# A fused attention and mixture-of-experts layer on 8 cores: the weight bound from a Gram product, rotation tables in two transfers, a mask by product, six experts in two token parts, and new order lists

## The chip, the cores and the metric

The kernel runs on the eight cores of one Trainium2 chip. Every core takes one sequence of the batch (512 tokens of 128 features) and holds all weights; no data passes between cores. The time of a run is that of the slowest core, in microseconds (us). Engines: PE is TensorE, ACT is ScalarE, DVE is VectorE, POOL is GpSimd; SP issues the transfers.

## The reference

```
x = x + attention(layernorm(x))      # 16 query heads, 4 key heads, width 8, rotary, causal
x = x + experts(layernorm(x))        # 16 experts, the 4 best of each token, inner width 128

logits = x @ router_w + router_b
scores = softmax of the 4 largest logits, 0 for the other experts
gu   = x @ gate_up_proj + gate_up_bias                 # for every expert
gate = min(gu[..., ::2], 7);  up = clip(gu[..., 1::2], -7, 7)
act  = (up + 1) * gate * sigmoid(1.702 * gate)
out  = sum over experts of scores * (act @ down_proj + down_bias)
```

Shapes: x 8x512x128, gate_up_proj 16x128x256, down_proj 16x128x128, all float32.

## The kernel before

Each engine runs a list of jobs that is written out by hand (TENSOR_ORDER, SCALAR_ORDER, VECTOR_ORDER, POOL_ORDER). Engines are coupled by semaphores only, so a job that waits holds up all that stands behind it in its own list. A name is a job with its indices: `M.3.5` on PE is one bank of score maxima, `M.3.5` on DVE its reduction.

**Start.** Halves B (tokens 256 to 511) and A (0 to 255) are normalised (st, av, pw, xn), transposed (xt, xc), and multiplied with the query and key weights (q, r, k, v). DVE rotates them with the tables in `con` (qc, qs, qa for queries, kc, ka for keys) and splits the result into three bf16 parts. PE spreads the parts by 0/1 matrices into `Ks` (K) and `Qs` (pr), through copies on ACT (Kl, pr) and DVE (Kh). `idle` jobs are products of zeros that nobody reads.

**Attention.** Token tiles are taken in the order 3, 2, 1, 0. For each tile and each pair of key heads (groups 0 to 7) PE computes scores with a causal mask (M, 44 banks), DVE reduces them to negative maxima (L922) and cuts them in bf16 parts (cut), PE turns these (T), ACT writes them into the free rows of `Qs` (mT). Then PE computes scores less their maxima (S, 40 products), ACT takes exponentials (E), GpSimd zeroes the upper triangle of the diagonal tiles (sel, 16 of them), PE multiplies with the values (V). The output goes through oT, on, onT, y, x1 (residual), x2n, x2 (the normalised expert input) and lg (router logits), tile by tile; cs and rt make the routing weights.

**Weight scale.** Expert weights are scaled by one factor and split in fp16 parts gu_hi (GpSimd, hi) and gu_lo (DVE, lo). The factor comes from a bound on the weights: ACT sums their absolute values per partition in four passes (ws, L731), DVE and PE take the largest (wm, flip, wtop, spread, wsc).

**Experts.** For each of 16 experts PE makes gate and up products (G, U: three fp16 products each), ACT applies a clipping Relu to both (RG L780, RU L789), GpSimd clips the up side from above (MN, L417), ACT applies the activation (GL), DVE multiplies both sides (AC, L1002), PE makes the down product (D), and DVE adds it with its routing weight (AD, L1014). The first four experts are done in three token parts (tiles 3 and 2, tile 1, tile 0), so that they can begin before the last tiles' inputs exist. The lines that the change and the prediction touch are the start jobs, L545 (S), L402 (sel), L617 (G, U), L731, L780, L789, L417, L1002 and L1014.

## Time and profile before

| | us |
|---|---|
| median of 3 runs (112.31 to 113.19) | 113.02 |
| the profiled execution | 112.75 |
| its span, slowest core (core 5) | 111.1 |
| spans of the eight cores | 109.8 to 111.1 |
| busy: PE, DVE, ACT, POOL | 100.7, 89.2, 83.7, 58.6 |

The span runs from the first to the last instruction of a core; 1.65 us of the profiled execution lie around it. Busy PE time counts the whole pipeline time of its products, so a busy PE may still have slack between products. Where a row says "xN", N instructions in a row were merged, and its length runs from the first start to the last end.

### The profile page before, as it was taken

Reading aid. Unit: us, or ns where it says so; the run is one execution under the profiler, and the core shown is the slowest. Engines: PE = TensorE matmul, PEld = TensorE weight load, DVE = VectorE, ACT = ScalarE, POOL = GpSimd, SP = SyncE. Lnnn points to the kernel's source line nnn. Section 1 sums busy time; section 2 is a strip of 40 time slices with the busy share of each in tenths; the row PEclk is TensorE's granted clock in tenths of the full one; section 3 lists DMA queues with packets and bytes.
Section 4 is the critical chain, followed back from the end, with each engine's and each line's share of the span. In section 5 each row is a group of like instructions: output and inputs, shape, how many; then the busy total and the mean of one; then the engine's idle time right before and its main releaser. Section 6 shows DMA issues by size and latency. Waiting matters only on the chain.

```text
span 111.1 us, 2236 instructions; the slowest of 8 cores (109.8 to 111.1 us)
## 1 busy us (share of the span) xinstructions
PE 100.7 (91%) x750; PEld 63.0 (57%) x750; DVE 89.2 (80%) x262; ACT 83.7 (75%) x173; POOL 58.6 (53%) x70
## 2 busy tenths in 40 slices
PE   4957979999999999999899998889999999999840
PEld 1335747775546364535436576655886676685630
DVE  0667589999899779915977888687899998899980
ACT  4012365897799898999966599999998999998600
POOL 6960000000044529999995721099996696884600
...
DMA packets 2604, 5.74 MB, mean 52 GB/s; under 512 B 656, under 2 KB 2080, under 8 KB 2336
## 3 DMA queue, kind: packets, MB, share of 16 engines
...
q8 instruction: 6, 0.10, 0.4%
...
HBM read 5.33 MB, written 0.26 MB: 50 GB/s over the span
## 4 chain that ended last, share of the span: by engine, by line
PE 54%; DVE 26%; ACT 8%; issue 6%; DMA 2%; POOL 1%; DVEq 0%; POOLq 0%; ACTq 0%
PE ps_s L617 11%; DVE negmax L922 9%; PE ps_s L545 7%; PE ps_o L559 7%; DVE acc L1014 5%; PE ps_m L670 4%; DVE acts L1002 3%; PE ps_m L519 3%; PE ps_x L670 3%; ACT glu L780 3%; PE ps_o L625 3%; ACT low L789 2%; DMA X<-x 2%; PE ps_m L517 2%; PE ps_o L670 2%
## 5 line engine op out<-in xcount | busy, mean ns | idle before, releaser
L417 POOL TENSOR_SCALAR low<-low 128x512 f32<-128x512 f32 x16 | 24.6, 1540 | 10.2 <-ACT low L789 9.4
L402 POOL TENSOR_SCALAR_AFFINE_SELECT probs<-probs 128x512 f32<-128x512 f32 x16 | 9.9, 636 | 28.4 <-ACT probs L745 28.4
L617 PE MATMUL ps_s<-x2hl,gu_hi 128*128 128x512 f16 (+2 forms) x96 | 21.0, 309 | 0.7 <-ACT low L789 0.2
L745 ACT ACTIVATE probs<-ps_s 128x512 f32<-128x512 f32 x40 | 21.0, 614 | 0.8 <-PE ps_s L545 0.5
L922 DVE TENSOR_REDUCE negmax<-ps_m 128x1 f32<-128x512 f32 (+3 forms) x30 | 18.0, 633 | 1.3 <-PE ps_m L519 1.3
L789 ACT ACTIVATE low<-ps_s,up_b,w_neg 128x512 f32<-128x512 f32 (+2 forms) x24 | 15.5, 652 | 0.7 <-PE ps_s L617 0.4
L780 ACT ACTIVATE glu<-ps_s,gate_b,w_neg 128x512 f32<-128x512 f32 (+2 forms) x24 | 15.2, 649 | 0.5 <-PE ps_s L617 0.5
L617 PE MATMUL ps_s<-x2hl,gu_lo 128*128 128x512 f16 (+2 forms) x48 | 14.5, 308 | 0.0
L1002 DVE SCALAR_TENSOR_TENSOR acts<-low,glu 128x512 f32<-128x512 f32 x16 | 12.8, 808 | 1.2 <-ACT glu L794 1.2
L392 POOL TENSOR_SCALAR gu_hi<-gu_s,w_scale 128x512 f16<-128x512 f32 x8 | 13.4, 1677 | 0.2
L545 PE MATMUL ps_s<-Qs,Ks 128*128 128x512 bf16 x40 | 13.5, 381 | 0.0
L794 ACT ACTIVATE glu<-glu,limit 128x512 f32<-128x512 f32 x16 | 11.3, 713 | 0.1
L617 PEld LDWEIGHTS ps_s<-x2hl,gu_hi 128*128 128x128 f16 x96 | 8.5, 100 | 4.8 <-ACT low L789 1.3
L559 PE MATMUL ps_o<-probs,Vs 128*32 128x512 f32 x80 | 10.6, 601 | 0.0
L519 PE MATMUL ps_m<-Ks,Qs 128*128 128x128 bf16 (+3 forms) x44 | 10.6, 298 | 0.0
L1014 DVE SCALAR_TENSOR_TENSOR acc<-ps_m,rt,acc 128x128 f32<-128x128 f32 x32 | 8.9, 339 | 0.7 <-PE ps_m L670 0.7
L670 PEld LDWEIGHTS ps_m<-dn_s,acts 128*128 128x128 f32 x64 | 8.2, 191 | 1.5 <-issue 0.5
L922 DVE TENSOR_REDUCE negmax<-ps_s 128x1 f32<-128x512 f32 (+3 forms) x14 | 8.9, 635 | 0.0
L670 PE MATMUL ps_m<-dn_s,acts 128*128 128x128 f32 x64 | 8.6, 278 | 0.0
L517 PE MATMUL ps_m<-mask,ident_bf 128*128 128x128 bf16 (+2 forms) x30 | 7.4, 246 | 0.5 <-ACT Qs L724 0.5
L625 PE MATMUL ps_o<-still 128*128 128x256 bf16 x44 | 7.4, 296 | 0.0
L914 DVE SCALAR_TENSOR_TENSOR gu_lo<-gu_s,w_scale,gu_hi 128x512 f16<-128x512 f32 x8 | 6.8, 845 | 0.0
...
## 6 DMA issues: line engine op xcount, KB each, us to landing
gu_s<-gate_up SPq DMA_DIRECT2D x1, 2048.0 KB, 14.4
...
con<-consts SPq DMA_DIRECT2D x1, 640.5 KB, 6.6
...
```

Of the source, the lines that this page charges most:

```text
L417: pool.first(g.tensor_scalar(low[:, e % RING], low[:, e % RING], 2 * LIMIT, None, ALU.min)).then_inc(clip_done, 1)
L519: last = pe.first(mm(bank[:, k, :], Qs[:, kk, heads * (b // 2) + k, cols(i)], Ks[:, half, kk, 0:w], start=False, stop=True, skip_group_che ...
L545: pe.first(mm(ps_s[:, s % SCORE_BANKS, :], Ks[:, half, kk, cols(j)], Qs[:, kk, :, cols(i)], start=True, stop=True)).then_inc(sc_mm, 1)
L559: last = pe.first(mm(ps_o[OW * k:OW * k + OW, :], Vs[:, j, k, :], probs[:, slot(t, j), k // 2, k % 2, :], start=(j == 0), stop=(j == i)))
L617: last = pe.first(mm(bank[:, at], w[:, e, which, :], x2hl[:, xp, at], start=(k == 0), stop=(k == 2)))
L670: last = pe.first(mm(down_bank[e % 4][:, cols(i)], acts[:, e % RING, cols(i)], dn_s[:, e, :], start=True, stop=True))
L745: act.first(a.activation(probs[:, slot(t, j), kk, half, :], ps_s[:, s % SCORE_BANKS, :], ACT.Exp)).then_inc(exp_done, 1)
L780: act.first(a.activation(glu[:, e % RING, at], ps_s[:, e % 2, at], ACT.Relu, bias=gate_b[:, e:e + 1], scale=w_neg[:])).then_inc(relu_done, 1)
L789: act.first(a.activation(low[:, e % RING, at], ps_s[:, 2 + e % 2, at], ACT.Relu, bias=up_b[:, e:e + 1], scale=w_neg[:])).then_inc(low_done, 1)
L922: dve.first(v.tensor_reduce(negmax[:, n, half, h0:h0 + heads], max_bank[c % MAX_BANKS][:, 0:heads * w].rearrange("p (h k) -> p h k", h=heads),
L1002: dve.first(v.scalar_tensor_tensor(out=acts[:, e % RING], in0=low[:, e % RING], scalar=LIMIT + 1.0, in1=glu[:, e % RING], op0=ALU.subtract ...
L1014: last = dve.first(v.scalar_tensor_tensor(out=y_out[:, i, :] if e == E - 1 else acc[:, t, :], in0=down_bank[e % 4][:, cols(i)], scalar=rt[ ...
```

## The change

- The weight bound: the four absolute sums on ACT go. PE multiplies the upper halves of the float32 weights (read as bf16, a step of four bytes) with themselves, 32 products of 128x128 that add up in one bank (gr.0 to gr.3). DVE takes the largest entry of each row (wm), then as before flip, wtop, spread; the square root is taken on GpSimd by a power of one half (root).
- The tables: `con` now holds the key tables and half B's query tables (769 columns), `con_a` half A's (512 columns), in a second transfer.
- The last tile's scores (groups 6 and 7) get the causal mask by a product ahead of the four diagonal S products; the four sel jobs of that tile go. GpSimd makes the mask at the start (late).
- Six experts instead of four are split, in two token parts (tiles 3 and 2, tiles 1 and 0). For these 12 parts the up side leaves PSUM on DVE (a multiply and an add, 128x256) instead of by Relu on ACT. GpSimd's clip now has two operations (max 0, min 14) for all 16 experts. The rings of `glu` and `low` grow from 4 to 6.
- `acc` and `y_out` take the place of `oT`.
- All four lists are new. Before, all 32 banks' M jobs up to M.3.7 stand ahead of S.1.1.1; now S.1.1.1 stands ahead of M.3.7, and all lo jobs stand ahead of x2n.0 (before, four of them stood behind it).

In the fences below rows are `line operation output<-inputs shape xcount`. PE at the start, before:

```order
L432 MATMUL ps_o<-still 128x512 x11
L625 MATMUL ps_o<-still 128x256 x2
L438 MATMUL ps_s<-ident,xn 128x128 x2
L444 MATMUL ps_s<-xT,w_s 128x256
L449 MATMUL ps_s<-xT,w_s 128x256
L438 MATMUL ps_s<-ident,xn 128x128 x2
L458 MATMUL ps_m<-xT,w_s 32x128 x8
L466 MATMUL ps_m<-w_s,xT 128x32 x4
L449 MATMUL ps_x<-xT,w_s 128x256
L444 MATMUL ps_x<-xT,w_s 128x256
L625 MATMUL ps_o<-still 128x256 x7
L480 MATMUL ps_s<-k_parts,selk_s 128x128 x12
```

and with the change:

```order
L452 MATMUL ps_o<-still 128x512 x11
L660 MATMUL ps_o<-still 128x256 x9
L458 MATMUL ps_s<-ident,xn 128x128 x4
L469 MATMUL ps_s<-xT,w_s 128x256
L478 MATMUL ps_m<-xT,w_s 32x128 x8
L464 MATMUL ps_s<-xT,w_s 128x256
L464 MATMUL ps_x<-xT,w_s 128x256
L469 MATMUL ps_x<-xT,w_s 128x256
L660 MATMUL ps_o<-still 128x256 x3
L486 MATMUL ps_m<-w_s,xT 128x32 x4
L660 MATMUL ps_o<-still 128x256 x6
L500 MATMUL ps_s<-k_parts,selk_s 128x128 x12
```

Seven idle products moved ahead of the first transposes, both halves' transposes stand together, and the keys (to ps_m, 32x128) come before the first full query product. DVE after the third tile's normalisation in the expert stage, before:

```order
L955 TENSOR_SCALAR x2n<-x,mv,rstd 128x128
L935 RECIPROCAL rden<-ps_m 128x16
L938 TENSOR_TENSOR on<-ps_m,rden 128x128
L974 NO_OP
L975 MATCH_REPLACE cut<-first,lg 128x24
L977 TENSOR_TENSOR chosen<-cut,lg 128x16
L914 SCALAR_TENSOR_TENSOR gu_lo<-gu_s,w_scale,gu_hi 128x512
L944 TENSOR_TENSOR x<-X,ps_m 128x128
```

and with the change:

```order
L989 TENSOR_SCALAR x2n<-x,mv,rstd 128x128
L1030 TENSOR_SCALAR low<-ps_s,w_neg,up_b 128x256
L969 RECIPROCAL rden<-ps_m 128x16
L972 TENSOR_TENSOR on<-ps_m,rden 128x128
L1030 TENSOR_SCALAR low<-ps_s,w_neg,up_b 128x256
L1008 NO_OP
L1009 MATCH_REPLACE cut<-first,lg 128x24
L1011 TENSOR_TENSOR chosen<-cut,lg 128x16
L1030 TENSOR_SCALAR low<-ps_s,w_neg,up_b 128x256 x2
L978 TENSOR_TENSOR x<-X,ps_m 128x128
```

Four of the twelve new up passes stand here, ahead of the last tile's residual, in place of one lo. The end of DVE's list, before:

```order
L1002 SCALAR_TENSOR_TENSOR acts<-low,glu 128x512
L1014 SCALAR_TENSOR_TENSOR acc<-ps_m,rt,acc 128x128 x4
L1002 SCALAR_TENSOR_TENSOR acts<-low,glu 128x512
L1014 SCALAR_TENSOR_TENSOR acc<-ps_o,rt,acc 128x128 x4
L1014 SCALAR_TENSOR_TENSOR y_out<-ps_x,rt,acc 128x128 x4
```

and with the change:

```order
L1043 SCALAR_TENSOR_TENSOR acts<-low,glu 128x512
L1055 SCALAR_TENSOR_TENSOR oT<-ps_m,rt,oT 128x128 x4
L1043 SCALAR_TENSOR_TENSOR acts<-low,glu 128x512
L1055 SCALAR_TENSOR_TENSOR oT<-ps_m,rt,oT 128x128 x4
L1055 SCALAR_TENSOR_TENSOR oT<-ps_o,rt,oT 128x128 x4
L1055 SCALAR_TENSOR_TENSOR oT<-ps_x,rt,oT 128x128 x4
```

Two additions (AD.13, AD.14) instead of one now stand between the last AC and the last AD.

The diff, cut to its core:

```diff
-TINY = 1.0e-28
+TINY = 1.0e-36
...
-CONST = {"cos_q": S, "sin_q": S, "cos_k": P, "sin_k": P, "ones_rows": 1}
+CONST = {"cos_k": P, "sin_k": P, "cos_B": S // 2, "sin_B": S // 2, "ones_rows": 1}
+CONST_A = {"cos_A": S // 2, "sin_A": S // 2}
...
-idle.0.2 xt.B q.B r.B xt.A k v r.A q.A idle.0.7 K.0 pr.B.0 pr.B.1 K.1 M.0.0 M.0.1 M.0.2 idle.0.3 pr.B.2 pr.B.3 M.0.3 pr.B.4
...
+idle.0.2 idle.0.7 xt.B xt.A r.B k q.B q.A r.A idle.0.3 v idle.0.6 K.0 pr.B.0 pr.B.1 K.1 M.0.0 idle.0.2 M.0.1 pr.B.2 M.0.2 pr.B.3
+pr.B.4 M.0.3 pr.B.5 pr.B.6 M.0.4 pr.B.7 pr.A.0 M.0.5 M.0.6 pr.A.1 M.0.7 pr.A.2 M.1.0 pr.A.3 pr.A.4 M.1.1 M.1.2 pr.A.5 pr.A.6
+M.1.3 T.0 M.1.4 pr.A.7 idle.0.1 M.1.5 S.0.3.0 M.1.6 S.0.3.1 M.1.7 S.0.0.0 S.0.0.1 M.2.0 S.0.1.0 M.2.1 S.0.1.1 M.2.2 S.0.2.0 T.1
+S.0.2.1 M.2.3 M.2.4 M.2.5 gr.0 M.2.6 gr.1 M.2.7 S.1.3.0 M.3.0 M.3.1 gr.2 S.1.3.1 M.3.2 gr.3 M.3.3 S.1.0.0 S.1.0.1 M.3.4 flip
...
-SPLIT = 4
-PART_TILES = ((0, 1), (2,), (3,))
+SPLIT = 6
+PART_TILES = ((0, 1), (2, 3))
...
+            sp.dma_start(con_a[:], consts_a).then_inc(con_a_in, 16)
...
+            def late_keys():
+
+                pool.first(g.memset(mask_t[:].bitcast(F32), 0.0)).then_inc(pads, 1)
+                pool.wait_ge(pads, 3)
+                pool.first(g.affine_select(out=mask_t[:], in_=mask_t[:], compare_op=ALU.is_ge, fill=NEG, base=0,
+                                pattern=[[0, NG], [1, P]], channel_multiplier=-1)).then_inc(late_rdy, 1)
...
+            def weights_root():
+                pool.wait_ge(x_read[0], filled("spread"))
+                pool.first(g.tensor_tensor(w_root[:], w_square[:], half[:], ALU.pow)).then_inc(root_done, 1)
...
-                pool.wait_ge(low_done, turns(e))
-                pool.first(g.tensor_scalar(low[:, e % RING], low[:, e % RING], 2 * LIMIT, None, ALU.min)).then_inc(clip_done, 1)
...
+                if e < SPLIT:
+                    pool.wait_ge(low_part, turns(e))
+                else:
+                    pool.wait_ge(low_done, e - SPLIT + 1)
+                pool.first(g.tensor_scalar(low[:, e % RING], low[:, e % RING], 0.0, 2 * LIMIT, ALU.max, ALU.min)).then_inc(clip_done, 1)
...
+                masked = GROUPS[n][0] == NT - 1 and j == i
+                if masked:
+
+                    pe.wait_ge(late_rdy, 1)
+                    pe.first(mm(ps_s[:, s % SCORE_BANKS, :], ident_bf[:], mask_t[:], start=True, stop=False))
...
+            def gram(c):
+                pe.wait_ge(gu_in, 16)
+                if free(f"gr.{GRAM - 1}"):
+                    pe.wait_ge(x_read[0], free(f"gr.{GRAM - 1}"))
                 else:
                     pe.wait_ge(done["qs.A"], 1)
+
+                upper = gu_s[:].rearrange("p e w f -> p (e w f)").bitcast(BF16).rearrange("p (n two) -> p n two", two=2)[:, :, 1]
+                blocks = 2 * E // GRAM
+                for k in range(blocks * c, blocks * (c + 1)):
+                    last = pe.first(mm(x_bank[0][:, 0:P], upper[:, cols(k)], upper[:, cols(k)], start=(k == 0), stop=(k == 2 * E - 1)))
+                if c == GRAM - 1:
+                    last.then_inc(x_fill[0], 1)
...
-            def sum_weights(c):
-                act.wait_ge(gu_in, 16)
-
-                q = slice(4 * c, 4 * c + 4)
-                act.alone()
-                a.activation(gu_hi[:, q].rearrange("p e w f -> p (e w f)"), gu_s[:, q].rearrange("p e w f -> p (e w f)"), ACT.Abs,
-                             accum_out=w_sum[:, c:c + 1]).then_inc(sum_done, 1)
...
-                act.first(a.activation(low[:, e % RING, at], ps_s[:, 2 + e % 2, at], ACT.Relu, bias=up_b[:, e:e + 1], scale=w_neg[:])).then_inc(low_done, 1)
+                act.first(a.activation(low[:, e % RING], ps_s[:, 2 + e % 2], ACT.Relu, bias=up_b[:, e:e + 1], scale=w_neg[:])).then_inc(low_done, 1)
...
+            def weights_largest():
+                dve.wait_ge(x_fill[0], filled(f"gr.{GRAM - 1}"))
+                dve.alone()
+                dve.first(v.tensor_reduce(w_all[:], x_bank[0][:, 0:P], AX_X, ALU.max)).then_inc(x_read[0], 1)
...
+                dve.wait_ge(root_done, 1)
+                dve.first(v.tensor_scalar(w_inv[:], w_root[:], 1.0 / W_TOP, None, ALU.mult)).then_inc(inv_done, 1)
+                dve.wait_ge(inv_done, 1)
                 dve.first(v.tensor_scalar(w_neg[:], w_inv[:], -1.0 / X_TOP, None, ALU.mult)).then_inc(scale_done, 1)
-                dve.first(v.reciprocal(w_scale[:], w_inv[:])).then_inc(scale_done, 2)
...
+            def up(e, part):
+
+                dve.wait_ge(up_mm, turns(e, part))
+                dve.wait_ge(biases, 2)
+                at = TOKENS[part]
+                dve.first(v.tensor_scalar(low[:, e, at], ps_s[:, 2 + e % 2, at], w_neg[:], up_b[:, e:e + 1], ALU.mult, ALU.add)).then_inc(low_part, 1)
```

## Rows read from the trace of the kernel before

**Rows 1.** The cores: span and mean granted TensorE clock.

```profile
core 0: 109.8 us, clock 0.997
core 5: 111.1 us, clock 0.980
```

**Rows 2.** Core 5: window, length, busy PE, PEld, DVE, ACT, POOL; clock, DMA, GB/s.

```profile
9.50:11.20 1.70, 1.62 (x25) 1.42 (x26) 1.63 (x7) 0.45 (x2) 0.00 (x0) 0.98 1.17 375
11.20:14.50 3.30, 3.30 (x14) 2.04 (x14) 2.01 (x8) 1.09 (x4) 0.00 (x0) 0.50 0.95 302
63.31:76.81 13.50, 12.57 (x115) 8.97 (x113) 10.62 (x57) 13.21 (x38) 6.02 (x6) 1.00 0.01 2
76.81:108.54 31.73, 29.47 (x196) 21.77 (x193) 29.89 (x83) 26.55 (x41) 21.85 (x15) 1.00 0.01 2
```

**Rows 3.** The chain of waits: start, length, engine and line.

```profile
13.06 1.49 PE ps_o L625 x7
...
47.74 0.22 PE ps_m L519 x4
...
59.82 0.77 PE ps_o L625 x7
```

**Rows 4.** Timeline of the start on core 5: start, length, engine, line, idle before.

```profile
7.32 1.29 DVE L829 TENSOR_SCALAR xn<-X,mv,rstd 128x128 f32<-128x128 f32 x2 [0.82 <-POOL rstd L370]
...
9.31 0.42 DVE L839 TENSOR_TENSOR rope_c<-ps_s,con 128x256 f32<-128x256 f32 x1 [0.70 <-DMA con<-consts]
...
9.65 0.41 DVE L847 TENSOR_TENSOR rope_s<-ps_s,con 128x256 f32<-128x256 f32 x1
...
17.16 1.29 DVE L922 TENSOR_REDUCE negmax<-ps_m 128x1 f32<-128x512 f32 x2
```

**Rows 5.** Timeline of core 0: its first reduction of maxima.

```profile
15.86 1.29 DVE L922 TENSOR_REDUCE negmax<-ps_m 128x1 f32<-128x512 f32 x2
```

**Rows 6.** DMA issues: size, us from issue to landing.

```profile
con<-consts SPq DMA_DIRECT2D x1, 640.5 KB, 6.6
```

**Rows 7.** Groups by line over the span: busy us, mean ns, idle before.

```profile
L417 POOL TENSOR_SCALAR low<-low 128x512 f32<-128x512 f32 x16 | 24.6, 1540 | 10.2 <-ACT low L789 9.4
...
L731 ACT ACTIVATE gu_hi<-gu_s 128x1024 f16<-128x1024 f32 x4 | 4.2, 1056 | 0.0
...
L385 POOL TENSOR_SCALAR gate_b<-gub_s 128x16 f32<-128x16 f32 x1 | 0.2, 203 | 0.1
```

**Rows 8.** The same by shape: ACT's Relu of the up side.

```profile
L789 ACT ACTIVATE low<-ps_s,up_b,w_neg 128x512 f32<-128x512 f32 x12 | 9.2, 770 | 0.6 <-PE ps_s L617 0.4
L789 ACT ACTIVATE low<-ps_s,up_b,w_neg 128x128 f32<-128x128 f32 x8 | 4.1, 515 | 0.0
L789 ACT ACTIVATE low<-ps_s,up_b,w_neg 128x256 f32<-128x256 f32 x4 | 2.3, 571 | 0.1
```

**Rows 9.** Timeline of the expert stage's head on core 5.

```profile
62.73 0.40 PE L591 MATMUL ps_x<-rw_s,x2s 128*128 128x16 f32 x2
...
63.31 0.17 DVE L962 SCALAR_TENSOR_TENSOR lg<-ps_x,rb_s 128x16 f32<-128x16 f32 x1 [0.38 <-PE ps_x L591]
...
76.81 0.69 DVE L1002 SCALAR_TENSOR_TENSOR acts<-low,glu 128x512 f32<-128x512 f32 x1 [0.52 <-ACT glu L794]
```

**Rows 10.** DVE groups between 63.3 and 76.81: busy us, mean ns.

```profile
L914 DVE SCALAR_TENSOR_TENSOR gu_lo<-gu_s,w_scale,gu_hi 128x512 f16<-128x512 f32 x2 | 1.5, 746 | 0.0
```

**Rows 11.** DVE timeline in the middle of the experts, core 5.

```profile
86.20 1.12 DVE L1014 SCALAR_TENSOR_TENSOR acc<-ps_x,rt,acc 128x128 f32<-128x128 f32 x4
87.24 0.68 DVE L1002 SCALAR_TENSOR_TENSOR acts<-low,glu 128x512 f32<-128x512 f32 x1
87.84 1.12 DVE L1014 SCALAR_TENSOR_TENSOR acc<-ps_m,rt,acc 128x128 f32<-128x128 f32 x4
88.88 0.97 DVE L1002 SCALAR_TENSOR_TENSOR acts<-low,glu 128x512 f32<-128x512 f32 x1
```

**Rows 12.** Timeline of the end on core 5: the last clip, products and additions.

```profile
101.60 3.08 POOL L417 TENSOR_SCALAR low<-low 128x512 f32<-128x512 f32 x2 [1.62 <-ACT low L789]
...
106.17 1.13 PE L670 MATMUL ps_x<-dn_s,acts 128*128 128x128 f32 x8 [0.51 <-DVE acts L1002]
107.41 1.13 DVE L1014 SCALAR_TENSOR_TENSOR y_out<-ps_x,rt,acc 128x128 f32<-128x128 f32 x4 [0.34 <-PE ps_x L670]
```

**Rows 13.** What DVE waited for after 76.9: us in total, times, longest.

```profile
DVE acts L1002 <- ACT glu L794: 1.2, 3, 0.5
DVE acc L1014 <- PE ps_m L670: 0.7, 1, 0.7
```

More of the change, by code:

```diff
@@ L350, in _ @@
             pool.first(g.memset(mhalf[:], -0.5)).then_inc(const_rdy, 1)
+            pool.first(g.memset(half[:], 0.5)).then_inc(const_rdy, 1)
             pool.first(g.memset(limit[:], LIMIT)).then_inc(const_rdy, 1)
@@ L553, in values @@
                     pe.wait_ge(o_ev, t)
-                if j == i:
+                if j == i and t < NT - 1:
                     pe.wait_ge(causal, 4 * (t + 1))
```

181 lines of the change are left out of this document (90 added, 91 removed).

## The prediction

> **What bounds the kernel now.** I read the cores first. The run ends with the slowest core, and core 5 ends 1.3 us after core 0 [rows 1]. The windows by stage show why: from 11.2 to 14.5 us core 5's granted TensorE clock was 0.50 of full speed, its lower level of 1.2 GHz, after a stretch in which PE had stood idle between short jobs [rows 2]. In the chain of waits seven idle products take 1.49 us there against 0.77 us later [rows 3]. Core 5's first maximum is reduced at 17.16, core 0's at 15.86 [rows 4, 5]: the whole difference of the two cores stands before that row. Then the timeline. Up to that point the bound is a chain over all engines: table transfer, rotation on DVE, splitting, spreading. Half A's normalisation ends at 8.61 and the first rotation waits 0.70 us for `con` [rows 4]. From there to the router logits of the first tile, 62.73 on PE [rows 9], PE is loaded nearly throughout. Counting columns by the order at 0.22 us per 512 (four products of 128 columns took 0.22 in the chain [rows 3]), with the value products at their 0.125 us each, I get about 42.8 us of the 46.1 between the first M and lg.0, so 3.3 us of stalls are spread over it. In the experts DVE is the bound: busy 29.89 of the last 31.73 us [rows 2], one AC and one AD in turn, 1.64 us per expert (86.20 to 87.84) when AC takes 0.68 us, more when it takes 0.97 [rows 11]. ACT is close behind with 26.55, PE with 29.47, much of that being pipeline time.
>
> **The change part by part.** The sum is made against the profiled execution, 112.75 us, which lies 0.27 below the median of the runs.
>
> Start. Half of the tables' columns (256 of 640.5 KB, [rows 6]) leave `con`; at the 302 to 375 GB/s of the windows [rows 2] it lands 0.7 to 0.85 us sooner, about 8.4 instead of 9.2, and half A's table arrives by 9.2, before it is used. The extra issue on SP delays only transfers whose landing the bandwidth sets, so nothing. Half A's deviation is asked of GpSimd ahead of half B's normalisation, so its 1.29 us of normalising [rows 4], which stretched while GpSimd worked, begins near 6.4 instead of 7.32. The nine idle products end by about 6.3, when the first transpose can start anyway. The keys come before q.B, and DVE does the key chain between the query steps. Walking these jobs with their own durations puts K.0 at 12.2 to 12.8 and the first reduction at 14.4 to 15.1. I take 14.75: 2.4 us before core 5's 17.16, of which 1.3 is the clock's; against core 0's 15.86 it is 1.1. Because PE is now fed from 6.2 with a gap of about 1 us at most, I expect no fall of the clock on any core. Bounds: 1.1 to 2.8 us gained on the slowest core.
>
> Added to PE between that point and lg.0: the Gram product and the mask products, less the idle products that now stand before the first maximum. 32 x 0.055 = 1.76 us (contiguous 128-column products with as many weight loads took 0.055 each [rows 3]); 4 x 0.22 = 0.88; 9 idle products at 0.77 / 7 = 0.11 each [rows 3] give back 0.99. Net +1.65. No row shows a product whose operands are read at a step of four bytes, so its cost lies between 0.055 and twice that, 0.11, as for float32 operands of the same bytes: the bounds are +1.65 and +3.4, and I take the lower, since the instruction streams as many columns as the row.
> For such a stream of weight load and product the Trainium skill, "TensorE: Matmul & The Clock Gate", section "Back-to-back issue gap", gives 81 ns per product of 128 columns; by it the Gram product would be 2.6 us and the sum 0.8 higher, where the row has 55 ns.
>
> Removed from ACT: four passes of 1.056 us [rows 7] and their accumulator reads, from between the pair copies. Exponentials can start some 5 us sooner, and PE's list places S jobs earlier, so part of the 3.3 us of stalls goes. PE's own load allows no more. I take 1.0 us (0 to 2). The chain of the scale itself gets longer (a root on GpSimd, and wsq waits for spread, which stands behind M.3.7 on PE): what is queued behind wsq on DVE is M.3.5 to M.3.7, while PE goes on with V.0, so at most some tenths, taken inside that range. The four selects of the last tile leave GpSimd; V.3.0 did not wait for them, so their going is worth nothing by itself. Sum up to lg.0 on core 5: -2.4 + 1.65 - 1.0 = -1.75, so 61.0 instead of 62.73.
>
> lg.0 to AC.0 on DVE: 13.50 us, busy 10.62 [rows 2]. Two lo go (2 x 0.66, their 0.746 [rows 10] less the overlap of neighbours), eleven up passes come. None is in the trace; the nearest row is the rotation product of the same 128x256 from PSUM, 0.42 long with the next one starting 0.34 later [rows 4]: 11 x 0.34 = 3.74. Busy becomes 13.0; of the 2.9 idle I keep 1.1, the latencies between dependent small instructions. 14.1, which is +0.6. At best the passes fall into the idle time and it is 13.0 (-0.5); at worst all idle stays, 15.9 (+2.4). ACT's side gets lighter: 8 short Relus of 0.515 and 4 of 0.571 go from the up side [rows 8], and it no longer limits the parts.
>
> AC.0 to the end of AD.15: 31.73. lo.7 goes (-0.66), RU.5.1 comes (+0.34). The last addition waited 0.34 for its product [rows 12]; with AD.13 and AD.14 between AC.15 and AD.15 this wait is covered. Of the 1.2 and 0.7 of waits for GL and D [rows 13] I let 0.4 go, since ACT is ahead and six buffers deep. Together -1.1 (0 to -2).
>
> Sum: 112.75 - 1.75 + 0.6 - 1.1 = 110.5.
>
> The clip on GpSimd. The one-operation form takes 1.54 us [rows 7]; a row with two operations exists for 16 columns only, 0.203 us [rows 7]. The second slot may cost nothing or a second pass, 3.1 us in all. I take nothing, because it is the same instruction with its second slot used. The first clip can start about 71.5, and 16 x 1.54 = 24.6 fits easily before the last AC.
> The Trainium skill, "GPSIMD Engine Reference", section "Elementwise — side-by-side cycle accounting", calls the loop bound by its ports up to two operations; by it the sum stays.
>
> **The rivals.** (B) *DVE gives it all back.* The up passes sit in DVE's list ahead of the residual and the routing, which everything behind waits for, and DVE is the bound already. For it: [rows 2]; against it: 2.9 us of idle time. With the worst case of 15.9 and no gain behind: 112.75 - 1.75 + 2.4 - 0.8 = 112.6. (C) *The clock still falls on some core.* The idle-to-busy pattern still has a gap while half A is normalised; then 1.3 us come back: 111.8. (D) *The clip becomes the bound.* With the last clip ending at 71.5 + 16c, and 111.1 - 104.68 = 6.4 us from its end to the end of the span [rows 12] (5.6 with nothing in between), the span exceeds 112.5, slower by over 1%, from c = 2.2 us on. At 3.1 us it is 71.5 + 49.6 + 5.6 + 1.65 = 128. For it: no long row of two operations; against it: the same opcode. (E) *The Gram product streams at half rate*, +1.75: 112.25; the later scale would also push hi and lo. That the change does not do what it says could hold for the masks: the removed selects were hidden and the new products are not, which is in the sum.
>
> **How the numbers follow.** Forecast 0.50, B 0.18, C 0.12, D 0.10, E 0.10. About 1% is what a measurement can tell, here 111.9 to 114.1 around the median. Faster by over 1%: the forecast and most of C, 0.61. Within 1%: B, E, the rest of C, a little of the forecast, less B's and E's upper ends, 0.26. Slower: D and those ends, 0.13. The range: below, the start's 2.8 and stalls of 2 give 109.1, so 109.0; above it takes in B and E with some of both, 113.3; D lies mostly outside.
>
> **What would show it.** First reduction of maxima near 14.75 on all cores with a clock of 1.00 up to 15 us; 32 Gram products at 0.055 apart; lg.0 on PE near 61.0; AC.0 near 75.7; up passes of 0.42 on DVE; clips still at 1.5 us; no wait before the last addition. The forecast is wrong if DVE waits in the part stage for PE or GpSimd, if V jobs wait for selects held up behind hi, or if a core's clock falls.

## The result and the profile after

The changed kernel takes 114.52 us (median of four runs, 114.22 to 114.87), the kernel before 113.03 us: 1.0149 times as long, with a 95% interval of 1.0101 to 1.0197. It is slower by 1.5%; the forecast was 110.5 us, and the result lies above the range of 109.0 to 113.3. Ratios and intervals here leave out runs in which the cores of one die ran longer at a lower clock, or that took over 1.5% longer than the fastest of their kernel.

The profiled execution took 114.73 us, against 112.75 before. The cores, by span and mean granted clock; core 7 is the slowest:

```profile
core 1: 111.6 us, clock 0.994
core 7: 113.2 us, clock 0.990
```

The four stages of the prediction on core 7, by windows (length; busy PE, PEld, DVE, ACT, POOL with counts; clock, DMA share, GB/s). They end at the first reduction of maxima, at lg.0 and at AC.0 on DVE, and at the end of AD.15:

```profile
0.00:16.38 16.38, 12.49 (x101) 7.47 (x101) 9.44 (x31) 5.67 (x13) 7.22 (x22) 1.00 0.86 223
16.38:63.94 47.56, 45.80 (x382) 27.46 (x381) 41.82 (x97) 34.98 (x75) 24.03 (x30) 1.00 0.11 37
63.94:79.74 15.80, 14.69 (x111) 10.02 (x108) 14.61 (x66) 10.97 (x28) 6.28 (x6) 1.00 0.01 2
79.74:110.61 30.87, 27.40 (x186) 21.09 (x186) 30.69 (x84) 23.14 (x35) 25.61 (x14) 1.00 0.00 1
```

Beside core 5 of before [rows 2, 4, 12]:

| Stage | before | after | forecast | missed by |
|---|---|---|---|---|
| start to first maxima | 17.16 | 16.38 (-0.8) | -2.4 | 1.6 |
| first maxima to lg.0 | 46.15 | 47.56 (+1.4) | +0.65 | 0.75 |
| lg.0 to AC.0 | 13.50 | 15.80 (+2.3) | +0.6 | 1.7 |
| AC.0 to end of AD.15 | 31.73 | 30.87 (-0.9) | -1.1 | 0.2 |

The last column sums to 4.25 us, the distance from 110.5 to 114.73 being 4.23. Each stage behind the first maxima takes the same time on all eight cores here, to 0.03 us, so a change in one stage can be read from one execution, even where the run's median moves by half a microsecond.

**Start.** DVE's rows of the statistics of x and of the first reduction, on core 7, and then on core 1:

```profile
3.60 0.49 DVE L842 BATCH_NORM_STATS2 stats<-X 128x6 f32<-128x128 f32 x2 [2.14 <-DMA X<-x]
6.01 0.49 DVE L842 BATCH_NORM_STATS2 stats<-X 128x6 f32<-128x128 f32 x2 [1.29 <-DMA X<-x]
16.38 1.29 DVE L956 TENSOR_REDUCE negmax<-ps_m 128x1 f32<-128x512 f32 x2
```

```profile
4.16 0.56 DVE L842 BATCH_NORM_STATS2 stats<-X 128x6 f32<-128x128 f32 x2
14.79 1.29 DVE L956 TENSOR_REDUCE negmax<-ps_m 128x1 f32<-128x512 f32 x2
```

On core 1, where half A of x is there early, the first reduction stands where the forecast had it. On core 7 DVE waits 1.29 us for that transfer. The distance from the statistics of half A to the first reduction is 10.37 us on core 7 and on each of the cores 0, 2, 3, 4 and 5 to 0.02, so between these cores the spread is that of this landing. Core 6 has half A as early as core 1 (4.19 us) and reduces first at 15.35, since its rotation waits for `con`:

```profile
9.36 0.43 DVE L875 TENSOR_TENSOR rope_s<-ps_s,con 128x256 f32<-128x256 f32 x1 [2.12 <-DMA con<-consts]
```

**On the way to lg.0** TensorE now waits once for longer. Its row, and DVE's rows ahead of it (core 7):

```profile
50.49 0.22 PE L551 MATMUL ps_x<-ident_bf,mcast 128*4 128x128 bf16 x1 [1.25 <-DVE mcast L963]
```

```profile
46.01 0.74 DVE L948 SCALAR_TENSOR_TENSOR gu_lo<-gu_s,w_scale,gu_hi 128x512 f16<-128x512 f32 x1
46.67 0.60 DVE L961 CAST mcast<-negmax 128x8 bf16<-128x8 f32 x1
47.31 0.63 DVE L963 TENSOR_TENSOR mcast<-negmax,mcast 128x8 bf16<-128x8 f32 x1
47.86 0.68 DVE L956 TENSOR_REDUCE negmax<-ps_s 128x4 f32<-128x512 f32 x1
48.46 0.73 DVE L948 SCALAR_TENSOR_TENSOR gu_lo<-gu_s,w_scale,gu_hi 128x512 f16<-128x512 f32 x1
49.12 0.60 DVE L961 CAST mcast<-negmax 128x8 bf16<-128x8 f32 x1
49.75 0.59 DVE L963 TENSOR_TENSOR mcast<-negmax,mcast 128x8 bf16<-128x8 f32 x1
```

T.6 needs cut.6 (49.12 and 49.75). Ahead of it DVE's list has lo.2 and lo.3, and the four tiny cut instructions take 0.6 us each, where such a pair took 0.17 each at its shortest in the kernel before. The Gram product itself is as priced, eight products to a row, which start 0.057 us apart when the last one's 0.22 us are taken off:

```profile
29.29 0.62 PE L637 MATMUL ps_x<-gu_s 128*128 128x128 bf16 x8
```

**In the experts** the groups by line (busy us, mean ns, idle before) have the clip, AC and the new up pass:

```profile
L437 POOL TENSOR_SCALAR low<-low 128x512 f32<-128x512 f32 x16 | 30.7, 1916 | 6.5 <-DVE low L1030 5.3
L1043 DVE SCALAR_TENSOR_TENSOR acts<-low,glu 128x512 f32<-128x512 f32 x16 | 14.2, 885 | 0.0
L1030 DVE TENSOR_SCALAR low<-ps_s,w_neg,up_b 128x256 f32<-128x256 f32 x12 | 6.3, 536 | 0.0
```

The clip takes 1.92 us instead of 1.54 [rows 7], the up pass 0.54 instead of the 0.42 of the row it was priced by. From AC.0 on DVE is busy for 30.69 of 30.87 us, and no wait is recorded for it. But AC of an expert may not start before that expert's clip has ended, and the starts show how near the two run (core 7):

```profile
74.53 31.86 POOL L437 TENSOR_SCALAR low<-low 128x512 f32<-128x512 f32 x16 [5.31 <-DVE low L1030]
90.64 1.03 DVE L1043 SCALAR_TENSOR_TENSOR acts<-low,glu 128x512 f32<-128x512 f32 x1
92.63 1.03 DVE L1043 SCALAR_TENSOR_TENSOR acts<-low,glu 128x512 f32<-128x512 f32 x1
104.47 1.92 POOL L437 TENSOR_SCALAR low<-low 128x512 f32<-128x512 f32 x1
106.58 0.67 DVE L1043 SCALAR_TENSOR_TENSOR acts<-low,glu 128x512 f32<-128x512 f32 x1
```

The sixteen clips run without a pause, one every 1.99 us. From AC.7 (90.64) to AC.15 (106.58) DVE takes 1.99 us an expert as well, where its own pace is 1.64 us [rows 11]. The last clip ends at 106.39, 0.19 us ahead of the last AC. So from AC.7 on DVE keeps the clips' pace, and the profile books the difference as busy time: these AC take 1.03 us, while AC.2 to AC.4, beside the same clips, take 0.68.

### The profile page after: what moved, and what is told of

Its sections match the earlier page's. It is cut to its first block, busy times and chain, and to the rows that moved or that the text cites. A ratio compares the mean times of both kernels' runs of the same rounds, so it can differ in the third digit from the quotient of the medians.

```text
span 113.2 us, 2276 instructions; the slowest of 8 cores (111.6 to 113.2 us)
## 1 busy us (share of the span) xinstructions
PE 100.4 (89%) x774; PEld 66.0 (58%) x774; DVE 96.6 (85%) x276; ACT 74.8 (66%) x149; POOL 63.2 (56%) x70
## 4 chain that ended last, share of the span: by engine, by line
PE 43%; DVE 32%; issue 11%; ACT 5%; DMA 2%; POOL 2%; DVEq 0%; POOLq 0%
DVE oT L1055 11%; PE ps_o L584 6%; PE ps_s L570 6%; PE ps_s L652 5%; PE ps_m L539 4%; PE ps_s L518 4%; DVE acts L1043 3%; PE ps_s L539 2%; DMA X<-x 2%; DVE negmax L956 2%; DVE low L1030 2%; PE ps_m L707 2%; PE ps_m L537 2%; PE ps_x L637 2%; DVE mcast L963 2%
## 5 line engine op out<-in xcount | busy, mean ns | idle before, releaser
L437 POOL TENSOR_SCALAR low<-low 128x512 f32<-128x512 f32 x16 | 30.7, 1916 | 6.5 <-DVE low L1030 5.3
L652 PE MATMUL ps_s<-x2hl,gu_hi 128*128 128x256 f16 (+1 forms) x88 | 20.7, 322 | 1.0 <-DVE x2hl L917 0.6
L419 POOL TENSOR_SCALAR_AFFINE_SELECT probs<-probs 128x512 f32<-128x512 f32 x12 | 8.0, 672 | 22.4 <-ACT probs L774 22.4
L809 ACT ACTIVATE glu<-ps_s,gate_b,w_neg 128x256 f32<-128x256 f32 (+1 forms) x22 | 14.3, 656 | 3.2 <-PE ps_s L652 2.9
L1043 DVE SCALAR_TENSOR_TENSOR acts<-low,glu 128x512 f32<-128x512 f32 x16 | 14.2, 885 | 0.0
L652 PE MATMUL ps_s<-x2hl,gu_lo 128*128 128x256 f16 (+1 forms) x44 | 14.1, 321 | 0.0
L1055 DVE SCALAR_TENSOR_TENSOR oT<-ps_m,rt,oT 128x128 f32<-128x128 f32 x32 | 8.9, 338 | 0.0
L817 ACT ACTIVATE low<-ps_s,up_b,w_neg 128x512 f32<-128x512 f32 x10 | 7.7, 767 | 1.8 <-PE ps_s L652 1.6
L766 ACT ACTIVATE Qs<-ps_x 4x512 bf16<-4x512 f32 x8 | 4.7, 588 | 4.6 <-PE ps_x L551 4.6
L761 ACT ACTIVATE Qs<-ps_s 128x256 bf16<-128x256 f32 x14 | 5.1, 383 | 2.4 <-PE ps_s L518 2.3
## 6 DMA issues: line engine op xcount, KB each, us to landing
con<-consts SPq DMA_DIRECT2D x1, 384.5 KB, 6.5
```

The source lines that it names most:

```text
L437: pool.first(g.tensor_scalar(low[:, e % RING], low[:, e % RING], 0.0, 2 * LIMIT, ALU.max, ALU.min)).then_inc(clip_done, 1)
L652: last = pe.first(mm(bank[:, at], w[:, e, which, :], x2hl[:, xp, at], start=(k == 0), stop=(k == 2)))
L809: act.first(a.activation(glu[:, e % RING, at], ps_s[:, e % 2, at], ACT.Relu, bias=gate_b[:, e:e + 1], scale=w_neg[:])).then_inc(relu_done, 1)
L1043: dve.first(v.scalar_tensor_tensor(out=acts[:, e % ACT_RING], in0=low[:, e % RING], scalar=LIMIT + 1.0, in1=glu[:, e % RING], op0=ALU.subt ...
L1055: last = dve.first(v.scalar_tensor_tensor(out=y_out[:, i, :] if e == E - 1 else acc[:, t, :], in0=down_bank[e % 4][:, cols(i)], scalar=rt[ ...
```

## The experiments

Each kernel was run beside the kernel before on the same chip; "stage" means one of the four above. First, four kernels that undo one thing each.

**a_one_op_clip.** In `clip`:

```diff
-                pool.first(g.tensor_scalar(low[:, e % RING], low[:, e % RING], 0.0, 2 * LIMIT, ALU.max, ALU.min)).then_inc(clip_done, 1)
+                pool.first(g.tensor_scalar(low[:, e % RING], low[:, e % RING], 2 * LIMIT, None, ALU.min)).then_inc(clip_done, 1)
```

> The changed kernel with the one-operand minimum of the kernel before in place of its two-operand clip (it leaves out the lower bound of the up side of experts 0 to 5, nothing else). Theory, contention: the clip is not the bound (GpSimd waited 5.3 us for DVE behind AC.0), but while it runs it slows DVE, whose AC took 0.885 us in the mean against 0.808 before. A clip of 1.54 us again gives back 16 x 0.08 = 1.2 us at most, so 113.3 to 114.0 us, with lg.0 to AC.0 still at 15.5 to 15.8 us. Rival, the clip bounds the experts: then AC.0 to the end falls by 2 us or more and the run is at 112.5 us or less. Rival, the clip costs nothing anywhere: 114.5 us.

Measured: 112.81 us, 1.0025 of before (1.0003 to 1.0046). Clip and AC on core 5, and the stage behind AC.0:

```profile
L437 POOL TENSOR_SCALAR low<-low 128x512 f32<-128x512 f32 x16 | 25.0, 1563 | 10.9 <-DVE low L1030 5.3 <-ACT low L817 4.9
L1043 DVE SCALAR_TENSOR_TENSOR acts<-low,glu 128x512 f32<-128x512 f32 x16 | 11.5, 721 | 0.0
```

```profile
78.85:108.51 29.66, 27.22 (x187) 21.02 (x186) 28.41 (x84) 23.13 (x35) 20.19 (x13) 1.00 0.00 1
```

The stage is 1.22 us shorter (29.66 against 30.88), the one ahead of AC.0 only 0.2. AC went from 0.885 to 0.721 us, although nothing in AC changed, and no wait of DVE for a clip is recorded in either kernel. AC is longer in the changed kernel mainly where it has caught up with the clips; here they pause six times and let it keep its own pace for most experts. So the second operand's price is paid by the clips' pace, and shows on DVE as longer AC. The median fell by more than the stages did, since this run's slowest start was 0.5 us earlier.

**b_two_op_clip.** The opposite edit in the kernel before.

> The kernel before with the two-operand clip alone. Contention: clips of 1.9 us instead of 1.54 keep GpSimd busy for 30.7 us, AC is slowed by about 0.08 us each, and the run is 0.5 to 1.2 us longer, 113.5 to 114.2 us. If the two-operand form is the bound, the 16 clips from about 71 us on end at 102 us, and more than 1.5 us are added. If the second operand is free for the rest of the kernel, 113.0 us.

Measured: 115.67 us, 1.0272 of before (1.0206 to 1.0337). Clip and AC, and GpSimd's last row (core 5):

```profile
L417 POOL TENSOR_SCALAR low<-low 128x512 f32<-128x512 f32 x16 | 32.7, 2042 | 5.3 <-ACT low L789 4.1
L1002 DVE SCALAR_TENSOR_TENSOR acts<-low,glu 128x512 f32<-128x512 f32 x16 | 13.1, 822 | 3.3 <-POOL low L417 2.3 <-ACT glu L794 0.9
```

```profile
78.94 27.87 POOL L417 TENSOR_SCALAR low<-low 128x512 f32<-128x512 f32 x13
```

Thirteen clips without a pause end at 106.81, and DVE waits for them. Here the clip is the bound, at 2.04 us each, and AC.0 to the end grows from 31.73 to 34.64 us. Where DVE has no recorded wait its rows look as in the changed kernel: AC of 1.03 us every 1.99 us (88.06 to 94.04), and the last one at 107.00, 0.19 us behind the last clip. The second of the three expectations held.

**a_up_on_act.** DVE's list loses its twelve RU jobs, ScalarE's gets them (behind or ahead of the RG of the same time), and `up` on ScalarE takes a part.

> The changed kernel with the twelve up passes of the two token parts on ScalarE as Relu, as the kernel before had them, instead of on VectorE. Theory, the passes load the engine that bounds: DVE gets rid of 11 x 0.46 = 5.1 us between lg.0 and AC.0 and ScalarE takes 12 x 0.57 = 6.8 us; the stage returns to 13.5 to 14.3 us from 15.8, and the run to 112.5 to 113.3 us. Rival, the passes sat in DVE's idle time and something else stretched the stage (the routing chain): then the stage stays at 15.8 or gets longer since ScalarE fills up, 114.5 to 116 us.

Measured: 119.37 us, 1.0624 of before (1.0581 to 1.0666). Core 1, where the clock stays at 1.00, shows the stage:

```profile
63.13:79.81 16.68, 13.99 (x111) 10.12 (x108) 9.72 (x55) 14.58 (x37) 7.01 (x6) 1.00 0.00 1
```

The stage got longer, 16.68 us. DVE's load fell from 14.6 to 9.7 us and bought nothing; ScalarE's rose from 11.0 to 14.6, and in the stage TensorE waits 2.3 us for ScalarE's Relus, where in the changed kernel it waited for none. So the run does not clear DVE's load of stretching the stage in the changed kernel: it puts another engine's in its place. DVE and ScalarE together are busy for 24.3 us here and 25.6 in the changed kernel, against 23.8 in the kernel before: six experts in two parts put more work ahead of AC.0 than four in three.

A large part of the 119.37 us is the clock. At the end of the stage TensorE waits once more for ScalarE, on every core; on core 7:

```profile
81.82 0.82 PE L652 MATMUL ps_s<-x2hl,gu_hi 128*128 128x512 f16 x2 [2.25 <-ACT low L818]
```

Behind this wait the granted clock falls to its lower level on five of the eight cores (length; busy PE, PEld, DVE, ACT, POOL; clock, DMA share, GB/s, core 7):

```profile
82.00:88.50 6.50, 6.50 (x24) 4.69 (x23) 3.26 (x8) 4.82 (x8) 6.18 (x5) 0.51 0.00 0
```

AC.0 to the end is 31.89 us on the three cores without the fall and 33.5 to 35.1 on the five with it. The five are of both dies, and all five runs have cores at 117 us or more, so this belongs to the kernel. Why three cores were spared is open.

**a_start_of_before.** The lists up to the first maxima as before, tables still in two transfers.

> The changed kernel with the start's order lists of the kernel before on TensorE, ScalarE and VectorE up to the first maxima (tables still in two transfers). Theory: the new order waits for half A of x, which landed late on most cores (first maxima at 10.4 us behind its landing), the old one for the table; the new start was worth 0.8 us on the slowest core, mostly because no core's clock fell. With the old order the clock falls again on some cores and the first reduction stands at 15.9 to 17.1 us: 114.5 to 115.5 us. Rival, the new order costs more by its wait for half A than it gives: then the old one is faster, 113.8 us or less.

Measured: 114.39 us, 1.0182 of before (1.0133 to 1.0231). On core 5:

```profile
5.22 0.49 DVE L841 BATCH_NORM_STATS2 stats<-X 128x6 f32<-128x128 f32 x2 [0.51 <-DMA X<-x]
15.65 1.29 DVE L955 TENSOR_REDUCE negmax<-ps_m 128x1 f32<-128x512 f32 x2
```

10.43 us again, on six cores of eight; the reduction stands at 15.61 on the two where half A is early (4.19 and 4.32 us). From 9.5 to 14.5 us the granted clock was 1.00 on all eight cores. So the order of the jobs is worth 0.06 us on the cores that end last, and 0.3 to 0.8 on cores with an early half A (15.35 and 14.79 in the changed kernel), which end first; it is the tables in two transfers that go with a clock that does not fall. Neither expectation held: the two orders are level for the run.

Second, four kernels on the stages.

**a_mixed_clip.** The two-operand clip for `e < SPLIT` alone; the others' Relu has the lower bound already.

> The changed kernel with the two-operand clip for experts 0 to 5 alone, which VectorE gives without a lower bound, and the one-operand minimum for experts 6 to 15, whose Relu has the lower bound already; nothing is left out. With the one-operand form for all, 2.04 to 1.56 us per clip and 0.88 to 0.72 us per AC were seen, and 1.2 us less behind AC.0. Theory, the two-operand form slows DVE while it runs: some 4 of the 16 AC run beside two-operand clips, so 0.9 us of the 1.2 come back: 112.9 to 113.7 us, AC.0 to the end about 30.0 us. Rival, what counts is that GpSimd runs without a pause, whatever the form: then AC stays at 0.85 us and the run at 114.2 us or more.

Measured: 113.83 us, 1.0107 of before (1.0047 to 1.0166). Ahead of AC.0 15.80 us, behind it 29.65: the full 1.22 us comes back without leaving anything out. The expectation had 0.9, counting the AC that run beside two-operand clips. Those six are as long as in the changed kernel (0.68, 0.89, 0.68, 0.68, 0.68, 0.76 us); what came back is the later ones, which no longer run at the clips' pace. GpSimd's ten and six (core 1):

```profile
L440 POOL TENSOR_SCALAR low<-low 128x512 f32<-128x512 f32 x10 | 15.1, 1514 | 3.7 <-ACT low L820 3.2
L438 POOL TENSOR_SCALAR low<-low 128x512 f32<-128x512 f32 x6 | 11.5, 1920 | 5.7 <-DVE low L1033 5.3
```

**a_selects.** `masked = False` in `scores`, the causal wait of V for the last tile again, and sel.3.* in GpSimd's list around rs.0 and behind pad.

> The changed kernel with the last tile masked by selects on GpSimd, as in the kernel before, instead of by four products. Theory, TensorE bounds the stretch from the first maxima to lg.0: 4 x 0.22 = 0.88 us less there, 46.7 instead of 47.56 us, and a run of 113.7 us. Rival, the end of that stretch is a chain over ScalarE, VectorE and TensorE in which twelve idle products stand, so two of the four products are covered: 0.4 us less or nothing. Rival, the selects come behind the splitting of the weights on GpSimd and V.3.0 waits for them: longer than 47.6 us.

Measured: 114.88 us, 1.0222 of before (1.0160 to 1.0283); to lg.0 48.05 us, 0.5 more. TensorE's waits in this stage:

```profile
PE ps_x L551 <- DVE mcast L963: 1.3, 1, 1.3
PE ps_x L611 <- DVE x2n L989: 0.9, 1, 0.9
```

The second was 0.3 us in the changed kernel: a select ahead of rs.0 holds up the root that x2n.0 needs. The four products for masks are the better way here; the third expectation came near, though it was rs.0 and not V.3.0 that came late.

**a_lo_behind_cuts.** In DVE's list:

```diff
-M.6.0 lo.2 cut.5 M.6.1 lo.3 cut.6 M.7.0 lo.4 M.7.1 lo.5 on.0 cut.7
+M.6.0 cut.5 M.6.1 cut.6 M.7.0 lo.2 lo.3 M.7.1 lo.4 on.0 cut.7 lo.5
```

> The changed kernel with lo.2 and lo.3 moved behind cut.5 and cut.6 in VectorE's list, and lo.5 behind cut.7. In the changed kernel T.6 waits 1.25 us on TensorE for cut.6, which stands behind two passes of 0.74 us. Theory, this wait is the lost relief of the forecast: first maxima to lg.0 falls from 47.56 us to 46.5 us, run at 113.5 us. Rival, the scores and values that follow T.6 have slack and the wait returns at on.0, x2n.0 or the exponentials: 47.3 us or more, run at 114.3 us.

Measured: 113.85 us, 1.0125 of before (1.0077 to 1.0174); to lg.0 46.77 us, 0.79 less. The wait of T.6 is gone, and TensorE now waits 0.7 us for on.1:

```profile
PE ps_m L601 <- DVE on L972: 0.7, 1, 0.7
```

**a_gram_quarter.** `for k in range(2 * c, 2 * (c + 1))` in `gram`, 8 products of 32.

> The changed kernel with 8 of the 32 products of the Gram sum (it leaves the bound to experts 0 to 3 of the weights, and nothing else). Theory, TensorE bounds from the first maxima to lg.0: 24 x 0.057 = 1.4 us less there, 46.2 instead of 47.56 us, and a run of 113.1 us. Rival, VectorE (busy without a pause from 36 to 52 us) bounds the second half of that stretch: 0.5 us less or nothing.

Measured: 114.24 us, 1.0159 of before (1.0110 to 1.0208); to lg.0 47.17 us. 24 products of 0.057 us are 1.4 us of TensorE, and taking them out gave 0.39. The rival held. That most of this work lay where TensorE would have waited for DVE is the reading that fits; T.6's wait for DVE is in the changed kernel 1.25 us.

Third, combinations.

**c_clip_lo.** a_mixed_clip and a_lo_behind_cuts together.

> The changed kernel with two edits, both seen alone before: the two-operand clip for experts 0 to 5 alone, and lo.2, lo.3 and lo.5 behind the cuts. If the terms of the stages add up, the first maxima to lg.0 take 46.77 us, lg.0 to AC.0 15.79 and AC.0 to the end 29.66: 2.0 us less than the changed kernel, 112.3 to 112.8 us, level with the kernel before. Rival: they share a cover, and the sum is less than 1.5 us: 113.1 us or more.

Measured: 112.21 us, 0.9977 of before (0.9949 to 1.0006), with 46.75, 15.79 and 29.66 us: the terms add up. The next three start from here.

**c_half_ups.** The up passes of experts 1, 3 and 5 on ScalarE, with the one-operand clip for these, and a semaphore for each bank of `ps_s`.

> As the run with both edits, and the up passes of experts 1, 3 and 5 on ScalarE as Relu. ScalarE was busy for 10.97 of 15.79 us between lg.0 and AC.0, VectorE for 14.59. Theory, the load of VectorE sets this stage: six passes of 0.46 us fewer give 2.3 to 2.8 us off it and ScalarE's six of 0.57 fit beside; lg.0 to AC.0 about 13.5 us, run at 110.0 to 111.0 us. Rival, the exponential half: ScalarE's own row of Relus delays GL.0 as with all twelve passes there (16.7 us): 14.8 us or more in this stage, run at 111.8 us or more.

Measured: 112.38 us, 0.9996 of before (0.9971 to 1.0020). Core 7 before and behind AC.0:

```profile
62.56:77.62 15.06, 13.72 (x107) 9.71 (x104) 11.93 (x62) 12.06 (x31) 6.43 (x6) 1.00 0.01 2
77.62:108.23 30.61, 27.74 (x191) 21.40 (x190) 27.81 (x83) 24.55 (x39) 20.63 (x14) 0.99 0.00 1
```

0.73 us less ahead, 0.95 more behind. With 2.7 us less on DVE neither engine is full in this stage, and it is still 15.06 us. DVE's load gave 0.73 us of the 2.3 to 2.8 expected; what sets the rest was not found.

**c_x_two_queues.** `a.dma_start(X[:, 0:2, :], ...)` as ScalarE's first instruction, half B alone on SP.

> As the run with both edits, and half A of x asked for on ScalarE's queue, beside half B on SP's, instead of second on SP's. In every kernel with the split tables the first reduction of maxima stood 10.37 us behind the statistics of half A, or later only where that began before 4.4 us. Theory, this landing sets the start: it comes 0.3 to 0.5 us sooner, the first reduction as well, 112.0 us. Rival, the bandwidth sets the landing and not the time of the issue: half A no sooner, half B later, 112.5 us or more.

Measured: 112.23 us, 0.9972 of before (0.9948 to 0.9996), level with c_clip_lo. Its statistics of half A start between 4.38 and 5.36 us on the eight cores, those of c_clip_lo between 4.20 and 5.62. The mean is 4.87 us in both. The issue half a microsecond sooner does not bring the landing forward.

**c_parts_of_before.** `SPLIT = 4`, three parts, up passes on ScalarE, one-operand minimum, lists of before from lg.0 on without the lo jobs (and all lo as in a_lo_behind_cuts).

> The changed kernel with lo.2, lo.3 and lo.5 behind the cuts, and from lg.0 on the expert stage of the kernel before: four experts in three parts, all up passes on ScalarE, one-operand minimum, its order lists less the three low-weight passes that are done by then. Theory, six experts in two parts only move work from behind AC.0 ahead of it: lg.0 to AC.0 12.5 to 13.5 us and AC.0 to the end 31.0 to 31.7 us, 44.0 to 45.0 together against 45.45 with the mixed clip: run at 111.5 to 112.4 us. Rival, the six experts are worth their load (PE and ScalarE freed behind AC.0): 112.8 us or more.

Measured: 112.24 us, 0.9983 of before (0.9959 to 1.0007). Core 7:

```profile
62.53:76.02 13.49, 12.47 (x115) 8.97 (x113) 9.77 (x56) 13.18 (x38) 5.72 (x6) 1.00 0.01 2
76.02:107.95 31.93, 29.23 (x196) 21.85 (x193) 27.87 (x82) 26.53 (x41) 23.73 (x13) 1.00 0.00 1
```

Together 45.42 us, against 45.45 with six experts in two parts and the mixed clip: the new division moves 2.3 us from behind AC.0 ahead of it, and nothing more. The rows show a second thing. DVE has three lo passes less than the kernel before, its load in the stage ahead is 9.77 us instead of 10.62 [rows 2], and that stage is as long as it was. So ahead of AC.0 DVE's load was not the bound before; ScalarE is busy for 13.18 of 13.49 us.

Behind AC.0 the load is 27.87 us instead of 29.89, and the stage 31.7 to 31.9 us on the eight cores. This settles less than it seems to, since only one of the three passes (0.7 us) stood there. The rest is AC, 0.69 us each instead of 0.81, and DVE now waits for the clips (what it waits for; then the shortest, median and longest clip in ns):

```profile
DVE acts L1045 <- POOL low L438: 2.6, 7, 0.5
```

```profile
L438 POOL TENSOR_SCALAR low<-low x16: 1483/1870/2063, 71.3 to 102.7; 128x512 f32<-128x512 f32 x16
```

These are one-operand clips, and half of them take 1.87 us or more. In the kernel before no clip took over 1.83 us, and AC up to 1.10. The loss of two instructions that overlap has moved from DVE to GpSimd, and what bounds the stage behind AC.0 stays open.

Last, three kernels for what was open.

**d_front.** c_parts_of_before with the lo jobs spread, lo.5 to lo.7 where the kernel before has them:

```diff
-... M.6.0 cut.5 M.6.1 cut.6 M.7.0 lo.2 lo.3 M.7.1 lo.4 on.0 cut.7 lo.5 on.1 lo.6 x1.0 lo.7 x2n.0 x1.1 on.2 x2n.1 x1.2 lg.0
+... M.6.0 cut.5 M.6.1 cut.6 M.7.0 lo.2 M.7.1 on.0 cut.7 on.1 lo.3 x1.0 lo.4 x2n.0 x1.1 on.2 x2n.1 x1.2 lg.0
```

> The changed kernel up to lg.0, with VectorE's low-weight passes spread so that none stands ahead of cut.5, cut.6, on.0, on.1 and x1.0 (lo.5 to lo.7 behind lg.0 again), and the expert stage of the kernel before in full. Theory, the rest of the lost relief is waiting for VectorE: TensorE waited 0.7 us for on.1 and 0.3 for x2n.0 with the first edit; without, first maxima to lg.0 is 45.8 to 46.2 us, the expert stage 13.5 + 31.7, run at 111.3 to 111.9 us. Rival, the Gram and mask products' own 1.7 us stay on TensorE's path whatever VectorE does: 46.6 us or more there, run at 112.2 us.

Measured: 111.39 us, 0.9871 of before (0.9822 to 0.9920): it beats both kernels, and leaves nothing out. Core 0, the three stages:

```profile
15.87:61.94 46.07, 45.42 (x380) 27.44 (x381) 39.34 (x94) 34.86 (x75) 23.59 (x30) 1.00 0.11 39
61.94:75.43 13.49, 12.59 (x115) 8.98 (x113) 10.77 (x58) 13.18 (x38) 6.02 (x6) 1.00 0.01 2
75.43:107.15 31.72, 29.46 (x196) 21.78 (x193) 29.87 (x83) 26.53 (x41) 20.23 (x14) 1.00 0.00 1
```

From the first maxima to lg.0 it needs 46.07 us, with all Gram and mask products in it, and the kernel before 46.15 without. The whole +1.4 of the changed kernel was waiting for DVE. The two expert stages are those of the kernel before, so the gain is the start: the latest first reduction of the eight cores is at 15.87 here and at 17.16 before, 1.3 of the 1.6 us between the medians.

**d_front_odd_ups.** The same with the six up passes of experts 1 and 3 on DVE, their clips with two operands, and a semaphore for each bank of `ps_s`.

> As that run, with the six up passes of experts 1 and 3 (two of 256 columns, four of 128) moved from ScalarE to VectorE. Theory, ScalarE and not VectorE bounds the expert stage of the kernel before (busy 13.18 of 13.49 us between lg.0 and AC.0, where three low-weight passes fewer on VectorE changed nothing): 2 x 0.46 + 4 x 0.34 = 2.3 us leave ScalarE, VectorE has 3.7 us of idle time; lg.0 to AC.0 11.7 to 12.5 us, run at 110.3 to 111.0 us. Rival, as the prediction had it, VectorE bounds: the stage stays at 13.5 us or gets longer, 111.9 us or more.

Measured: 118.73 us, the median of five. In four of them one or two cores stand at 117 us; the fifth took 114.08. Core 7 has 15.49 us ahead of AC.0 and 32.33 behind.

```profile
61.79:77.28 15.49, 12.00 (x111) 8.53 (x109) 12.59 (x63) 11.72 (x32) 6.22 (x6) 1.00 0.01 2
```

```profile
PE ps_s L660 <- DVE low L1041: 3.1, 4, 1.0
```

ScalarE is relieved by 1.5 us and the stage is 2 us longer, as no engine is full any more. The second row is TensorE's largest wait in the stage: four times it finds the bank of `ps_s` not yet read by DVE, 3.1 us in all. DVE's list has the routing of a tile between two up passes. Cores 2 and 3 have the same waits, and behind them the clock falls, as in a_up_on_act (core 3):

```profile
75.70:86.00 10.30, 10.30 (x33) 5.95 (x34) 5.82 (x13) 5.88 (x12) 6.60 (x5) 0.50 0.00 0
```

This costs these two cores 4.8 us. That ScalarE's load bounded the stage before is therefore not shown by this run; it shows what an up pass in DVE's list costs when its bank must come free in time.

**d_all.** That kernel with AC.15 ahead of AD.13, and half A on ScalarE's queue.

> As the run with the odd experts' up passes on VectorE, with AC.15 ahead of AD.13 in VectorE's list and half A of x on ScalarE's queue. Theory: the last addition no longer waits 0.34 us for its products, and the latest half A lands 0.2 us sooner: 0.3 to 0.5 us less than that run. Rival: AC.15 has to wait for ScalarE's last passes, and the additions behind it as well: 0 to 0.5 us more.

Measured: 114.47 us, 1.0138 of before (1.0087 to 1.0190). Ahead of AC.0 15.50 us, behind it 32.60 against 32.33: AC.15 put forward costs 0.3 us. The rival held. In one of its four runs two cores stand at 117 us again (119.12 us).

## Why the prediction was wrong

**Start, missed by 1.6 us.** The step walked the jobs with core 5's own transfers, in which half A of x is there at 4.58 us. In the profiled run before, other cores had it as late as 5.37, and after as late as 6.01. The run ends with the core whose half A lands last: its reduction is at 6.01 + 10.37 = 16.38. In the fifteen kernels with the split tables the statistics of half A start at 4.7 us or later on 87 cores; on 77 of them the first reduction stands 10.36 to 10.46 us behind, whatever the order, and on the others up to 11.95. For an early landing the walk was right on core 1 (14.79) and not on core 6 (15.35). There a second term fails: `con`, at 384.5 KB instead of 640.5, was to land at about 8.4 us. It takes 6.5 us from issue to landing on core 7, against 6.6 before [rows 6], and on the three cores where DVE waits for it, it is there at 8.66, 9.18 and 9.36 us.

What the step had right is the clock. Between 11.2 and 14.5 us it was at 0.50 to 0.59 on two of eight cores in each of the two kernels with one table (0.50 is the lower of its levels, 1.2 GHz), and at 1.00 on every core of the fifteen with two. That is the part of the start that reaches the run. The idle time that the prediction gives as the reason does not lie in the row it names, where TensorE is busy for 1.62 of 1.70 us, but before it: from 5 to 10 us TensorE was busy for 3.08 and 3.22 us on the two cores whose clock fell, less than on the other six. That this idle time is the cause is not shown: in a_start_of_before core 3 was busy for only 2.60 us of that stretch, and its clock stayed at 1.00.

**First maxima to lg.0, missed by 0.75.** The added products were priced right: 32 in groups of eight at 0.057 us apart. The Trainium skill's 81 ns for such a product ("TensorE: Matmul & The Clock Gate", section "Back-to-back issue gap") is not what the row shows. The step of the relief failed. 1.0 us of stalls was to go because ScalarE is lighter; instead a new one came, as the lists put lo.2 and lo.3 ahead of the cuts that T.6 waits for. The relief is real in sum: d_front has 1.7 us of it, and that pays for both kinds of products. That it comes from ScalarE's lighter load was not tried; TensorE's recorded waits in this stage are only 0.5 us in the kernel before and 0.3 in d_front. I read the load of DVE in this stage and not which of its jobs stood ahead of one that TensorE waits for.

**lg.0 to AC.0, missed by 1.7.** The term was 11 x 0.34 for the up passes. They follow each other at 0.46 us where two stand together (0.99 us for two, 0.53 for one), so 11 x 0.46 = 5.06, 1.3 more. The row chosen is an operation on two tensors with no scalar pointer; this one has two. Busy comes to 14.61 against 10.62 - 1.32 + 5.06 = 14.36, 0.25 more, and the idle time was 1.2, near the 1.1 forecast. That fills the time. But a sum of DVE's load is not the whole account: c_half_ups took 2.7 us from DVE there, and gave ScalarE 1.1, and the stage gave 0.73. Six experts in two parts put more of the experts' work ahead of AC.0; c_parts_of_before gives the stage back its 13.49 us, and takes 2.3 us for it behind.

**AC.0 to the end, missed by 0.2, by two misses that cancel.** That the sum came near is luck. Without the dearer clip the stage would have gained 2.07 us (a_one_op_clip) and not 1.1; c_parts_of_before shows 2.3 us as the work that had moved ahead. The clip took 1.22 of it back. It was priced at nothing "because it is the same instruction with its second slot used": it takes 1.92 us beside 1.54. This is the mechanism of rival D, nearly at its threshold. D let the clips start at 71.5 us and found the run over 1% longer from 2.2 us a clip on. They started at 74.53, as the first one waits for the up passes, and took 1.99 us each; the end, 106.39, is the one that D's count gives for 2.18.

**DVE as the bound of the experts** [rows 2] fell ahead of AC.0, where c_parts_of_before took 0.9 us from DVE for nothing. Whether ScalarE's load or the order of its list sets that stage is not settled; d_front_odd_ups was meant to tell and brought a new wait instead. Behind AC.0 it is open. The busy share of 94% is partly AC lengthened beside clips, up to 1.10 us where it can take 0.68; c_parts_of_before took that away, and DVE waited for the clips instead.

Of the rivals, B has the stage right: its worst case for lg.0 to AC.0 was +2.4, and +2.3 came. D's mechanism is there, at 1.99 us a clip where D worked out 3.1, and cost 1.2 us. C and E did not occur.
